# Six output turns by the seven-product scheme, their way back added in the next turn's banks

## What was changed

Heads 4 to 27 are now six turns of four by seven products, and two turns of two heads follow in place of four. The additional turn's weight forms are made in groups 4 to 6 ("side"). The transposes of the way back go into the same bank as the tiles of the first turn behind (kind "both"). The five last pieces move from heads 26 to 30 to heads 30 and 31; ScalarE rounds them at the end of the head, and TensorE waits for them where it uses them.

```diff
-TURNS = (2, 2, 4, 4, 4, 4, 4, 2, 2, 2, 2)
-BY_SEVEN = range(2, 7)
+TURNS = (2, 2, 4, 4, 4, 4, 4, 4, 2, 2)
+BY_SEVEN = range(2, 8)
...
-W_TURNS = {2: 0, 3: 1, 8: 2, 9: 3, 10: 4}
+W_TURNS = {2: 0, 3: 1, 8: 3, 9: 4, 10: 5}
+SIDE = 2
+SIDE_AT = {(4, "C"): S_P1, (4, "B"): S_P2, (5, "A"): S_P4, (5, "C"): S_P5, (5, "B"): S_P7, (6, "A"): S_P6,
+           (6, "C"): S_P3}
...
-    made = n - 1 - BY_SEVEN[-1]
-    return [(kind, n - 1, t) for t in range(B) for kind in ("tile", "back")
-            if kind == "tile" or made == 1 + t // HALF]
+    return [("both" if n - 1 == BY_SEVEN[-1] + 1 else "tile", n - 1, t) for t in range(B)]
...
-        for i in range(C + 1):
-            pieces_at[LAST - 1 - C + i] += [("last", i)]
+        pieces_at[LAST - 1] += [("head", LAST), ("last", 0), ("last", 1)]
+        pieces_at[LAST] = [("last", 2), ("last", 3), ("last", 4)]
...
+            def side_hi(g, where):
+                if (g, where) in SIDE_AT:
+                    i = SIDE_AT[g, where]
...
+                    k, uses = out_at(SIDE, i)
+                    act.wait_ge(wo_stored[k], 16 * uses)
+                    act.activation(wo_out[k][:, 0, :].bitcast(F32R), side_from[i], ACT.Copy).then_inc(form_hi_made, 1)
...
                 for n in pieces_of(h):
-                    piece_hi(n)
+                    if split[n][0] == "head":
+                        piece_hi(n)
...
                 second_half_rounded(h)
                 if 0 < h and h + 2 < H:
                     exp_scores(h + 2, 1)
+                for n in pieces_of(h):
+                    if split[n][0] == "last":
+                        piece_hi(n)
...
-                    ins = pe.transpose(bank[:, q * P:(q + 1) * P], acc_seven[:, blk, q % 2, at], ident[:, :])
-                ins.then_inc(out_projected, 1)
+                    pe.matmul(bank[:, q * P:(q + 1) * P], acc_seven[:, blk, q % 2, at], ident[:, :], start=q == 0,
+                              stop=False, is_transpose=True, skip_group_check=True)
...
+                if kind == "both":
+                    put_back(i, bank)
+                return put_out(n, i, bank, turn, start=kind == "tile")
...
             def project_base(t):
...
+                if t == 0:
+                    pe.wait_ge(piece_lo_made, base_pieces)
...
             def add_delta(t):
                 pe.wait_ge(hw_lo_made, t + 1)
+                if t == 0:
+                    pe.wait_ge(piece_lo_made, len(split))
...
-            pe.wait_ge(piece_lo_made, len(split))
             pe.wait_ge(ag_loaded, 16)
             for t in range(4):
                 last_out(t)
```

More of the change, by code:

```diff
@@ L70 @@
 W_OUT_PLACES = 4
-W_TURNS = {2: 0, 3: 1, 8: 2, 9: 3, 10: 4}
+W_TURNS = {2: 0, 3: 1, 8: 3, 9: 4, 10: 5}
 W_BEFORE_X = 2
+SIDE = 2
+SIDE_STEPS = (S_P1, S_P2, S_P4, S_P5, S_P7, S_P6, S_P3)
+SIDE_AT = {(4, "C"): S_P1, (4, "B"): S_P2, (5, "A"): S_P4, (5, "C"): S_P5, (5, "B"): S_P7, (6, "A"): S_P6,
+           (6, "C"): S_P3}
 TURN_OF = [n for n, size in enumerate(TURNS) for _ in range(size)]
@@ L113, with in_forms @@
 COUNT = {item: m for m, item in enumerate(WORK)}
+def in_forms(n):
+    return n % 2 == 0 if n < BY_SEVEN[0] else (n - BY_SEVEN[-1]) % 2 == 0
 def done_with(n):
-    return 1 + max(COUNT[item] for item in work_behind(n + 1) if item[0] != "back")
+    return 1 + max(COUNT[item] for item in work_behind(n + 1))
 def form_table():
@@ L330, in program, with stores, of_side @@
         wo_out = [t_raw[3], t_sum[0], t_sum[1], t_raw[1]]
+        def stores(k, m):
+            plain = m - (m > SIDE)
+            return plain if k == 3 else 2 * plain + (STEPS if k == 2 and m > SIDE else 0)
         def out_at(m, i):
-            return (3, m) if i == S_P3 else (i % 3, 2 * m + i // 3)
+            if m == SIDE:
+                return 2, stores(2, m) + SIDE_STEPS.index(i)
+            return (3, stores(3, m)) if i == S_P3 else (i % 3, stores(i % 3, m) + i // 3)
+        side_a11, side_a12 = wo_raw[:, 0, :], wo_raw[:, 1, :]
+        side_a21, side_a22 = t_sum[0][:, 0, :], t_sum[0][:, 1, :]
+        side_from = {S_P1: side_a11, S_P2: side_a12, S_P4: side_a22, S_P5: side_a22, S_P7: side_a21, S_P6: side_a22,
+                     S_P3: side_a12}
+        def of_side(i):
+            return STEPS * SIDE + SIDE_STEPS.index(i) + 1
         pieces_at = {h: [("head", h)] for h in STANDARD}
-        for i in range(C + 1):
-            pieces_at[LAST - 1 - C + i] += [("last", i)]
+        pieces_at[LAST - 1] += [("head", LAST), ("last", 0), ("last", 1)]
+        pieces_at[LAST] = [("last", 2), ("last", 3), ("last", 4)]
         split = [piece for h in STANDARD for piece in pieces_at[h]]
+        base_pieces = split.index(("last", C - 1)) + 1
         piece_of_head = {h: split.index(("head", h)) for h in STANDARD}
@@ L356, in piece_place @@
                 j = i - FIRST_OF[TURN_OF[i]]
-                if TURN_OF[i] % 2 == 0:
+                if in_forms(TURN_OF[i]):
                     return w_ring[j][:, 0, :].bitcast(F32R), w_ring[j][:, 1, :].bitcast(F32R)
@@ L366, in attn_place @@
             j = h - FIRST_OF[TURN_OF[h]]
-            both = forms if TURN_OF[h] % 2 == 0 else attn_std
+            both = forms if in_forms(TURN_OF[h]) else attn_std
             return both[:, 2 * j, :], both[:, 2 * j + 1, :]
@@ L513, in load_wo @@
             def load_wo(m, r):
-                if m in (0, W_BEFORE_X):
+                if m in (0, SIDE + 1):
                     for i in range(STEPS):
-                        sp.wait_ge(t_lo_made[i], (0 if i == S_P1 else 1) + m // W_BEFORE_X)
+                        sp.wait_ge(t_lo_made[i], (0 if i == S_P1 else 1) + (m > SIDE))
                     sp.wait_ge(first_t_lo, 2)
@@ L521, in load_wo @@
                     if r == 1:
-                        sp.wait_ge(wo_stored[3], 16 * m)
+                        sp.wait_ge(wo_stored[3], 16 * stores(3, m))
                 first_head = FIRST_BY_SEVEN + 2 * PAIRS * m
@@ L527, in load_wo, with load_side, store_side @@
                                  src.rearrange("q p n -> p q n")).then_inc(wo_loaded, 16)
+            def load_side():
+                for k in (1, 2):
+                    sp.wait_ge(wo_stored[k], 16 * stores(k, SIDE))
+                first_head = FIRST_BY_SEVEN + 2 * PAIRS * SIDE
+                for to, r, c in ((side_a11, 0, 0), (side_a12, 0, 1), (side_a21, 1, 0), (side_a22, 1, 1)):
+                    src = w_o[first_head + c:first_head + c + 2 * PAIRS - 1:2, :, r * D // 2:(r + 1) * D // 2]
+                    sp.dma_start(to.rearrange("p (q n) -> p q n", q=PAIRS),
+                                 src.rearrange("q p n -> p q n")).then_inc(wo_loaded, 16)
+            def store_side(g, where):
+                if (g, where) in SIDE_AT:
+                    i = SIDE_AT[g, where]
+                    sp.wait_ge(form_lo_made, of_side(i))
+                    sp.dma_start(wo_scr[SIDE, i, :, :, :], wo_out[2][:, :, :]).then_inc(wo_stored[2], 16)
             def store_wo(m, steps):
@@ L536, in wait_forms_stored @@
                 for k, s in enumerate(wo_stored):
-                    sp.wait_ge(s, 16 * (1 if k == 3 else 2) * len(BY_SEVEN))
+                    sp.wait_ge(s, 16 * stores(k, len(BY_SEVEN)))
             def load_form(n, i):
@@ L568, in load_first @@
                 sp.wait_ge(form_lo_made, STEPS * len(BY_SEVEN))
-                sp.wait_ge(wo_stored[3], 16 * len(BY_SEVEN))
+                sp.wait_ge(wo_stored[3], 16 * stores(3, len(BY_SEVEN)))
                 wait_stored(X_FIRST)
@@ L589, in _ @@
                     store_wo(W_TURNS[g - 1], (S_P6, S_P7, S_P4, S_P3))
+                store_side(g - 1, "B")
+                if g == 4:
+                    load_side()
                 if g > 2 and g in W_TURNS:
@@ L614, in _ @@
                         store_wo(W_TURNS[g], (S_P1, S_P2, S_P5))
+                    store_side(g, "A")
                     for t in places:
@@ L625, in _ @@
                         store_c21(g, t)
+                    store_side(g, "C")
                     if g == 0:
@@ L919, in wo_hi @@
                     act.activation(wo_out[k][:, 0, :].bitcast(F32R), wo_from[i], ACT.Copy).then_inc(form_hi_made, 1)
+            def side_hi(g, where):
+                if (g, where) in SIDE_AT:
+                    i = SIDE_AT[g, where]
+                    if i in (S_P1, S_P2, S_P4):
+                        act.wait_ge(wo_loaded, 64 * (SIDE + 1))
+                    else:
+                        act.wait_ge(form_summed, 4 * SIDE + (S_P5, S_P7, S_P6, S_P3).index(i) + 1)
+                    k, uses = out_at(SIDE, i)
+                    act.wait_ge(wo_stored[k], 16 * uses)
+                    act.activation(wo_out[k][:, 0, :].bitcast(F32R), side_from[i], ACT.Copy).then_inc(form_hi_made, 1)
             def copy_x(b):
@@ L980, in _ @@
                     wo_hi(W_TURNS[g], (S_P1, S_P2, S_P5))
+                side_hi(g, "A")
                 for t in range(PLACES):
@@ L984, in _ @@
                 next_hi(g, S_P7)
```

(45 more changed lines are left out.)

## The program it belongs to

```python
# x (8,128,512), ctx (8,128,512); H = 32 heads of 128; all float32
def attention(h, kv):
    h_q, h_k, h_v = rmsnorm(h) @ w_q.T, kv @ w_k.T, kv @ w_v.T        # 512 -> 32*128
    s = softmax(where(mask, h_q @ h_k.T + position_bias, -inf))       # per head
    return h + (s @ h_v) @ w_out.T                                    # 32*128 -> 512
x = x + tanh(g_xattn) * attention(layernorm(x), ctx)
# the last stage: a base projection, and the two best of 8 experts of rank 16
y = layernorm(x)
x = x + tanh(g_ffn) * (y @ W_base.T + b_base + experts(y) * SCALING)
```

## Baseline

| what | value |
|---|---|
| median of three runs | 831.75 us |
| the profiled execution, its span | 831.42 us, 829.6 us |
| PE (matmul) busy | 819.0 us, 99% of the span |
| VectorE, ScalarE, GpSimd busy | 543.6, 454.1, 443.9 us |
| granted TensorE clock | 1.00 |
| from 767.2 us to the end of the span | 62.4 us |
| TensorE's waits for the accumulation of L1494 | 1.0 us in 3 |

### Its profile

How to read it: one execution, slowest core, us unless ns; L and a number is a source line. 1 busy time by engine, 2 the same in 40 slices (tenths; PEclk the granted TensorE clock), 3 DMA queues, 4 the chain that set the end, 5 groups by cost and what they waited for, 6 DMA issues and landing times. The chain is left out here.

```text
span 829.6 us, 13347 instructions
## 1 busy us (share of the span) xinstructions
PE 819.0 (99%) x4310; PEld 692.2 (83%) x4310; DVE 543.6 (66%) x1301; ACT 454.1 (55%) x1098; POOL 443.9 (54%) x321
## 2 busy tenths in 40 slices
PE   9999999999999999999999999999999999999997
PEld 7788888888888888888888898888888888888876
DVE  6976486924443495747574567877777777666774
ACT  4745364646354554636363676677667665545332
POOL 0186436361625355443611566877776776464365
PEclk9999999999999999999999999999999999999999
DMA  7465769866363628697769798878788778542011
GB/s 253 148 218 200 271 228 355 298 237 226 127 217 138 216 70 298 213 326 254 279 254 318 256 372 256 281 256 294 261 288 274 273 257 282 189 133 64 1 38 64
DMA packets 105827, 186.35 MB, mean 225 GB/s; under 512 B 8480, under 2 KB 50592, under 8 KB 105760
## 3 DMA queue, kind: packets, MB, share of 16 engines
q1 hardware_dynamic: 105760, 185.52, 64.8%
HBM read 114.71 MB, written 70.78 MB: 224 GB/s over the span
## 5 line engine op out<-in xcount | busy, mean ns | idle before, releaser
L716 POOL TENSOR_TENSOR w_lo<-w_raw,w_hi 128x1024 fp32r<-128x1024 f32 x33 | 82.0, 2483 | 195.0 <-ACT w_hi L860 194.9
L995 ACT ACTIVATE probs<-probs,neg_max 128x128 f32<-128x128 f32 x256 | 99.3, 391 | 43.8 <-DVE neg_max L1408 43.4
L752 POOL TENSOR_TENSOR probs<-probs,prob_scale 128x512 f32<-128x512 f32 x64 | 66.7, 1042 | 85.5 <-DVE prob_scale L1419 83.6
L860 ACT ACTIVATE w_hi<-w_raw 128x1024 fp32r<-128x1024 f32 x59 | 62.4, 1059 | 70.6 <-PE extra L1700 58.9
L1698 PE MATMUL chain<-t_hi,w_hi 128*128 128x512 f32 x256 | 100.0, 391 | 0.0
L1700 PE MATMUL chain<-t_hi,w_lo 128*128 128x512 f32 x256 | 99.6, 389 | 0.0
L1699 PE MATMUL chain<-t_lo,w_hi 128*128 128x512 f32 x256 | 99.6, 389 | 0.0
L744 POOL TENSOR_TENSOR full_bias<-mask_bias,pos_bias 128x1024 f32<-128x1024 f32 x32 | 76.5, 2390 | 35.3 <-DMA pos_bias<-in_bias 17.7
L1698 PE MATMUL extra<-t_hi,w_hi 128*128 128x512 f32 x192 | 74.9, 390 | 0.0
L1699 PE MATMUL extra<-t_lo,w_hi 128*128 128x512 f32 x192 | 74.7, 389 | 0.0
L1700 PE MATMUL extra<-t_hi,w_lo 128*128 128x512 f32 x192 | 74.7, 389 | 0.0
(11 more groups left out here) (219 smaller groups left out, 2076.3 us busy)
## 6 DMA issues: line engine op xcount, KB each, us to landing
w_ring<-wo_scr SPq DMA_DIRECT2D x35, 512.0 KB, 5.7
kT<-k_scr SPq DMA_DIRECT2D x32, 512.0 KB, 4.2
qT<-q_scr SPq DMA_DIRECT2D x32, 512.0 KB, 5.3
v<-v_scr SPq DMA_DIRECT2D x32, 512.0 KB, 4.8
v_scr<-dve_out SPq DMA_DIRECT2D x48, 256.0 KB, 4.2
k_scr<-dve_out SPq DMA_DIRECT2D x48, 256.0 KB, 2.4
q_scr<-dve_out SPq DMA_DIRECT2D x48, 256.0 KB, 4.1
wo_scr<-t_sum SPq DMA_DIRECT2D x20, 512.0 KB, 3.4
```

The lines of the kernel that those rows point to most:

```text
L716: pool.tensor_tensor(w_lo[i][:, :], w_from[i][:, :], w_hi[i][:, :].bitcast(F32), ALU.subtract).then_inc(w_lo_made[i], 1)
L752: pool.tensor_tensor(probs[p][:, a:b, :], probs[p][:, a:b, :], prob_scale[:, p, a:b].unsqueeze(2).broadcast_to([P, HALF, P]), ALU.mult).th ...
L860: act.activation(w_hi[i][:, :], w_from[i][:, :], ACT.Copy).then_inc(w_hi_made[i], 1)
L995: ins = act.activation(probs[p][:, b, :], probs[p][:, b, :], ACT.Exp, bias=neg_max[:, p, b:b + 1], scale=-1.0, accum_out=sums[:, p, b:b + 1])
```

## Timing with the edit

Change in run time: +0.22%.

The changed kernel takes 833.69 us, the kernel before beside it 831.89 us (medians of 15 runs each): ratio 1.0022, 95% interval 1.0015 to 1.0029. The profiled execution took 833.06 us, its span is 831.2 us. TensorE does less and yet the kernel ends later.

A forecast was written before the change was run, and what follows sets the result against it. TensorE was taken to bound the kernel, busy 819.0 of 829.6 us. Fewer matmuls -2.7, accumulation waits -0.5, hand-over stall +5.5 and give-back -0.4 sum to +1.9 us: forecast 833.6 us, range 830.6 to 835.6.

The forecast's parts named there:

- The hand-over to the last stage: Before the last stage's first transposition: TensorE stands still about 5.5 us while the last weight pieces and bias scaling finish.
- Twelve matmuls fewer: Attention stretch: 12 matmuls of 128x512 drop out, at 0.23 us from start to start, saving 2.7 us, not 4.7.
- the merging: Way back in attention, no longer in banks of its own: about half of three accumulation waits, 1.0 us together, goes.
- The later tiles give back: Last stage, behind TensorE's stall: later tiles recover perhaps 0.4 us of about 5.5, as TensorE has few gaps there.
- The additional weight forms in the projections: Projection groups: seven additional weight forms are made where the vector engines have room, and should cost nothing.

## Review

### Why the prediction was right: the lost time, the saved time and errors that cancel

**The main cause of the slower kernel, shown.** The last stage's first normalisation stands behind the last weight piece in GpSimd's program. That piece (`w_b`) uses the place of the piece two before it, so its load is issued only when the remainder of that piece is made, behind the last attention copy (at 770.70 us); then come its rounding (773.38), its remainder (774.08) and the bias scaling (775.33), and only then, at 776.99, the power that the normalisation needs and whose input was there at 771.40. TensorE waits 5.1 us for the first normalised tile. With the piece's rounding and remainder put behind the first normalisations, and the bias scaling ahead, the wait is gone and the kernel takes 827.56 us, 0.57% less than before the change, where the change as made takes 0.22% more. With the scaling alone put ahead the wait falls by the scaling's duration, from 5.11 to 3.53 us.

**The forecast was 833.6 us; 833.69 was measured.** Its steps:

- *The hand-over to the last stage costs 5.5 us.* Right. It was summed from single durations of the trace before: rounding 0.6, remainder 1.28, load 2.9, rounding and remainder 1.9, scaling 1.6. In the changed kernel, from the end of the last attention copy (768.78) to the power (776.99) it is 8.2 us, forecast 8.5 (0.2 of the difference is the load, put at 2.9, which took 2.7 us from its issue to the rounding; the shortest load into that tile before took 2.6); TensorE's first transposition comes 5.28 us later against the first tile of the last turn. What made the step findable was that TensorE had next to no slack there in the trace before: the copy of the first normalised tile ended at 777.07, and TensorE turned it at 777.29.
- *Twelve matmuls fewer save 2.7 us, at 0.23 us from start to start, not at 0.39 us a record.* The attention stretch became 4.31 us shorter. No run takes the twelve matmuls alone, but the runs do not contradict the 2.7: the rest, 1.6 us, agrees with the merging, that is with adding the way back in the tiles' own banks. With the way back in banks of its own again the stretch took 2.15 us more, with four waits; the kernel before had three, and three quarters of 2.15, an estimate, are 1.6.
- *The merging saves half of 1.0 us.* Mis-sized. All three waits went, and the forecast took them at the idle time that the view of waits shows. That view counts from the modelled end of the record before, and these ends lie behind the start of the next matmul even where nothing waits (records of 0.39 us that start 0.23 us apart). At each of the three places in the kernel before, the next matmul starts 0.95 us behind the start of the four transpositions, while only 0.34 or 0.35 us is shown as wait; the transpositions alone take up to 0.44. By the difference above about 1.6 us went, three times the forecast. One of the three places, kernel before:

```profile
747.96 0.60 PE L1945 MATMUL extra<-ident,acc_seven 128*128 128x128 f32 x4
748.91 0.50 PE L1896 MATMUL extra<-w_ring,forms 128*128 128x512 f32 x1 [0.35 <-DVE acc L1494]
```

- *The clock was not in the sum.* Behind the wait of 5.1 us the granted clock was 0.50, and the first two transpositions of the last stage lay 3.32 us apart in place of 1.83. With 20 matmuls filled into the wait the tile came as late, the clock stayed at 1.00, the two lay 1.89 us apart, and the kernel took 0.20% less.
- *The later tiles give back 0.4 us.* It was 1.4 us. In the profiled executions about half of that only takes up what the low clock had cost: with 20 matmuls filled into TensorE's wait, and the clock up, the later tiles gave back 0.8 us. TensorE's waits for the experts' weighted results are a part of it: 2.3 us in the last stage before (1.4 and 0.9 us), 1.5 us after the change. With `w_b` behind the first normalisations, and so without the stall, they are back at 1.4 and 0.9.
- *The additional weight forms in the projections cost nothing.* Right: the distance of the two kernels at the end of the projections, 0.57 us, stands at 77 us already, and is no more than the 0.6 us by which the four experiments' traces, with the same projections, differ among themselves (475.03 to 475.63 us at the first attention product).

So the direction was right for the reason given. That the number fits to 0.1 us is luck: the unforeseen clock (+1.5) and the start (+0.6) were offset by the under-sized merging (-1.1) and the larger give-back (-1.0), half of which belongs to the clock.

That GpSimd did not take the power first, with its input ready 5.6 us earlier (771.40 against 776.99), follows from its fixed order. The Trainium skill, "PSUM — Partial Sum Buffer", section "Engine vs sequencer instructions", says that the queues of ScalarE, VectorE and GpSimd are strictly first in, first out. The trace agrees: the power starts at 776.99, behind the remainder and the scaling that stand ahead of it in the program; with the scaling put ahead it starts at 775.52, and with the last piece put behind as well at 772.52.

The Trainium skill, "TensorE: Matmul & The Clock Gate", Part 1, names two levels of the clock, 1.2 and 2.4 GHz, and a distance of 426.7 ns between the starts of matmuls of 512 columns at the lower one. The trace agrees: at the granted 0.50, starts lie 0.43 us apart (two matmuls in a row at 781.02 and 781.45), at 1.00 0.23.

### What to carry to other kernels

When weights are awaited later by the engine that uses them, look at the program order of the engines that prepare them: whatever stands behind their last piece is now late as well, used or not. A load that reuses a place starts a whole round of load, rounding and remainder behind the piece that held it, so the last piece of a chain belongs behind the first work of the next stage. And count TensorE's gaps by the distance of starts, since the ends of its records are modelled, and its waits are counted from these ends.

### What the runs showed of the hardware

A wait of 5.1 us of TensorE cost more than itself: 1.5 us more passed between the first two transpositions behind it, and with matmuls filled into the wait the last stage was 0.76 us shorter. A wait of 3.5 us, in the run with only the scaling put ahead, brought the clock down too, and there it came down only when TensorE was already at work again:

```profile
774.00:778.00 4.00, 0.64 (x5) 0.64 (x6) 0.94 (x3) 1.66 (x3) 3.40 (x7) 1.00 0.00 0
778.00:779.00 1.00, 1.00 (x5) 0.81 (x4) 0.00 (x0) 1.00 (x3) 0.21 (x1) 0.64 0.00 0
779.00:780.00 1.00, 1.00 (x3) 0.66 (x3) 0.81 (x5) 0.16 (x1) 0.00 (x0) 0.50 0.00 0
```

TensorE resumes at 777.37, but only behind 778 does the clock fall (0.64 and then 0.50). In this run, what the wait did to the clock is seen in the stretch behind it, not in the wait itself.
